# Row products and maxima 13 slots ahead of the transposed products, where they ran 16 ahead

## The diff under test

A constant `AHEAD = 13` says by how many slots the row products and their maxima run ahead of the transposed products; before it was two quads, 16 slots. The split of a quad's maxima, their turn and their copy come three slots later in the slots of the quad before. The start does 13 slots of row products instead of 16 before the first iteration, and the last full iteration does three more. `_banks` works out other banks for this order, and some sums at the start use `o_bank` instead of two of the shared banks.

```diff
@@ -60,6 +60,7 @@
 K_BLOCKS = ((0, 2, 2), (1, 1, 1))
 PV_SLOTS = (0, 2, 4, 6)
 TILES = 16 * QUADS
+AHEAD = 13
 
 
 
@@ -94,7 +95,7 @@
     _place(V_AT[_h], "pre", "V", _h)
 for _k in range(QUADS):
     _place(8 * _k + 1, "att", "OT", _k)
-    _place(8 * _k + 2, "att", "MT", _k)
+    _place(8 * _k + 5, "att", "MT", _k)
 for _n in range(2):
     _place(AT_AT[_n], "post", "AT", _n)
     _place(OP_AT[_n], "post", "OP", _n)
@@ -107,7 +108,7 @@
 
 
 LAST_JOBS = {}
-for _t, _jobs in JOBS.items():
+for _t, _jobs in sorted(JOBS.items()):
     for _cat, _name, _n in _jobs:
         _t2 = {"A": 35 + 2 * _n, "B": 37 + 2 * _n, "DN": 14 + _n}.get(_name, _t)
         LAST_JOBS.setdefault(_t2, []).append((_cat, _name, _n))
@@ -121,8 +122,6 @@
 ORDER = [job for t in sorted(JOBS) for job in JOBS[t]]
 HELD = {"S": 1.0, "ST": 0.9, "OT": 1.5, "MT": 1.4, "X1T": 1.6, "QK": 1.4, "V": 1.4, "AT": 2.5, "OP": 1.5, "X2T": 2.5, "A": 2.5,
         "B": 1.5, "DN": 1.5}
-POOL_OF = {}
-SHARED = (0, 1, 2, 3, 4, 5, 6)
 
 
 def _banks():
@@ -132,10 +131,10 @@
         bank = {}
         for t in range(8 * QUADS):
             k, m = t // 8, t % 8
-            items = ([("S", 16 * ((k + 2) % QUADS) + 2 * m + j) for j in range(2)] + [("ST", 16 * k + 2 * m + j) for j in range(2)]
+            items = ([("S", (2 * (t + AHEAD) + j) % TILES) for j in range(2)] + [("ST", 16 * k + 2 * m + j) for j in range(2)]
                      + [job[1:] for job in JOBS.get(t, ())])
             for name, n in items:
-                x = min(POOL_OF.get(name, SHARED), key=lambda x: free[x])
+                x = min(range(7), key=lambda x: free[x])
                 bank[name, n] = x
                 free[x] = t + HELD[name] + (0.4 * (n % 2) if name in ("S", "ST") else 0)
         free = [f - 8 * QUADS for f in free]
@@ -605,10 +604,11 @@
             def iteration(i, att, pre, post, down):
                 for t in range(8 * QUADS):
                     k, m = t // 8, t % 8
-                    if k + 2 < QUADS and att:
-                        scores(i, k + 2, m)
-                    if k + 2 >= QUADS and pre:
-                        scores(i + 1, k + 2 - QUADS, m)
+                    u = t + AHEAD
+                    if u < 8 * QUADS and att:
+                        scores(i, u // 8, u % 8)
+                    if u >= 8 * QUADS and pre:
+                        scores(i + 1, u // 8 - QUADS, u % 8)
                     if att:
                         transposed_scores(i, k, m)
                     if m in PV_SLOTS and (att if k else post):
@@ -625,14 +625,14 @@
 
             pe.wait_ge(qk_abs, 1)
             for c in range(EC):
-                mm = pe.matmul(banks[2][:, :], ones[:, :], raw[:, c, :], start=(c == 0), stop=(c == EC - 1))
+                mm = pe.matmul(o_bank[:, :], ones[:, :], raw[:, c, :], start=(c == 0), stop=(c == EC - 1))
             mm.then_inc(qk_sum_ready, 1)
             for j in range(4):
                 pe.wait_ge(qk_split, 2 if j < 2 else 4)
                 dense("QK", j, 0)
 
             pe.wait_ge(abs_done, 6)
-            pe.matmul(banks[3][:, 0:5], ones[:, :], abs_sums[:, 0:5], start=True, stop=True).then_inc(scale_ready, 1)
+            pe.matmul(o_bank[:, 0:5], ones[:, :], abs_sums[:, 0:5], start=True, stop=True).then_inc(scale_ready, 1)
             pe.wait_ge(vo_split, 2)
             for h in range(2):
                 dense("V", h, 0)
@@ -640,8 +640,8 @@
             for m in range(SLOTS):
                 scores(0, 0, m)
             dense("MT", 0, 0)
-            for m in range(SLOTS):
-                scores(0, 1, m)
+            for u in range(SLOTS, AHEAD):
+                scores(0, u // 8, u % 8)
             iteration(0, True, True, False, False)
             pe.wait_ge(vo_split, 4)
             pe.wait_ge(ternary, 3)
@@ -728,7 +728,7 @@
             def iteration(i, att, pre, post, down):
                 for t in range(8 * QUADS):
                     k, m = t // 8, t % 8
-                    if m == 3 and (att if k < 7 else pre):
+                    if m == 6 and (att if k < 7 else pre):
                         copy_max_rows(*job_batch("att", "MT", k, i))
                     if m == 7 and (att if k else post):
                         copy_o(*((i, k - 1) if k else (i - 1, QUADS - 1)))
@@ -881,9 +881,9 @@
                     k, m = t // 8, t % 8
                     if att if k < 7 else pre:
                         b, q = job_batch("att", "MT", k, i)
-                        if m == 0:
+                        if m == 3:
                             split_max_high(b, q)
-                        if m == 1:
+                        if m == 4:
                             split_max_low(b, q)
                     if m == 2 and (att if k >= 2 else post):
                         out_recip(*job_batch("att", "OT", k, i))
@@ -926,10 +926,11 @@
                         ln_stats_written(0, i + 1)
                     if t == LN2_AT[1] - 1 and post:
                         ln_stats_written(1, i - 1)
-                    if k + 2 < QUADS and att:
-                        row_maxima(i, k + 2, m)
-                    if k + 2 >= QUADS and pre:
-                        row_maxima(i + 1, k + 2 - QUADS, m)
+                    u = t + AHEAD
+                    if u < 8 * QUADS and att:
+                        row_maxima(i, u // 8, u % 8)
+                    if u >= 8 * QUADS and pre:
+                        row_maxima(i + 1, u // 8 - QUADS, u % 8)
 
 
             dve.memset(ones[:, :], 1.0).then_inc(consts, 1)
@@ -961,7 +962,7 @@
                 xh_low(0, c)
             dve.wait_ge(ld_w["qk"], 16)
             dve.wait_ge(qk_sum_ready, 1)
-            dve.tensor_reduce(qk_l1[:, :], banks[2][:, :].rearrange("p (s n) -> p s n", s=2), AX.X, ALU.max).then_inc(qk_unit, 1)
+            dve.tensor_reduce(qk_l1[:, :], o_bank[:, :].rearrange("p (s n) -> p s n", s=2), AX.X, ALU.max).then_inc(qk_unit, 1)
             dve.wait_ge(qk_unit, 1)
             dve.tensor_scalar(unscale[:, 2:4], qk_l1[:, :], 1.0 / ROW_SUM, FLOOR, ALU.mult, ALU.max).then_inc(qk_unit, 1)
             dve.wait_ge(qk_unit, 2)
@@ -1013,7 +1014,7 @@
                 dve.tensor_tensor(parts[:, 1, 1, a, :], v, parts[:, 1, 0, a, :], ALU.subtract).then_inc(first_rope, 1)
 
             dve.wait_ge(scale_ready, 1)
-            dve.tensor_scalar(unscale[:, 0:2], banks[3][:, 3:5], 1.0 / HALF_SUM, FLOOR, ALU.mult, ALU.max).then_inc(vo_unit, 1)
+            dve.tensor_scalar(unscale[:, 0:2], o_bank[:, 3:5], 1.0 / HALF_SUM, FLOOR, ALU.mult, ALU.max).then_inc(vo_unit, 1)
             dve.wait_ge(vo_unit, 1)
             dve.reciprocal(upscale[:, 0:2], unscale[:, 0:2]).then_inc(vo_unit, 1)
             dve.wait_ge(vo_unit, 2)
@@ -1025,7 +1026,7 @@
             dve.wait_ge(lam_done, 1)
             dve.tensor_tensor(neg_lam[:, :], neg_lam[:, :], lam_e[:, 0:1], ALU.subtract).then_inc(lam_done, 1)
 
-            dve.tensor_scalar(scales[:, :], banks[3][:, 0:3], 1.0 / (HIDDEN * E), None, ALU.mult).then_inc(setup, 1)
+            dve.tensor_scalar(scales[:, :], o_bank[:, 0:3], 1.0 / (HIDDEN * E), None, ALU.mult).then_inc(setup, 1)
             dve.wait_ge(setup, 1)
             dve.tensor_scalar(half[:, :], scales[:, :], 0.5, None, ALU.mult).then_inc(setup, 1)
             dve.tensor_scalar(neg_half[:, :], scales[:, :], -0.5, None, ALU.mult).then_inc(setup, 1)
@@ -1050,8 +1051,8 @@
                 row_maxima(0, 0, m)
             split_max_high(0, 0)
             split_max_low(0, 0)
-            for m in range(SLOTS):
-                row_maxima(0, 1, m)
+            for u in range(SLOTS, AHEAD):
+                row_maxima(0, u // 8, u % 8)
             iteration(0, True, True, False, False)
             iteration(1, True, True, True, False)
             for i in range(2, B - 1):
```

## What the kernel has to compute

```python
q = _rope_interleaved((x @ Wq.T).reshape(b, t, 2 * H, HD), cos, sin)
k = _rope_interleaved((x @ Wk.T).reshape(b, t, 2 * H, HD), cos, sin)
v = (x @ Wv.T).reshape(b, t, H, 2 * HD)
p1 = softmax(q1 @ k1.T * scale)          # max over each row is taken off before exp
p2 = softmax(q2 @ k2.T * scale)
attn = p1 @ v - lam * (p2 @ v)
attn = attn * rsqrt(mean(attn * attn) + EPS) * gamma * (1.0 - LAMBDA_INIT)
x = x + attn.reshape(b, t, -1) @ Wo.T
x = x + (silu(ln(x) @ w1q.T) * (ln(x) @ w3q.T)) @ w2q.T
```

## Baseline

| | |
|---|---|
| time, median of 3 runs | 1026.04 us (1023.96 to 1026.95) |
| profiled execution, its own time | 1024.97 us |
| its span in the trace | 1023.1 us |
| TensorE busy | 865.9 us, 85% |
| VectorE busy | 871.8 us, 85%, of it 647.1 us row maxima (1024 of 682 ns) |
| ScalarE busy | 731.9 us, 72%, of it 559.4 us exponentials (1024 of 600 ns) |
| GpSimd busy | 605.3 us, 59% |
| granted TensorE clock, mean | 0.942 |

### One profiled run, no edit

The page is one execution under the profiler, slowest core; times in us unless marked ns, Lnnn a source line. Parts: engine busy times, 40 slices in busy tenths (PEclk is TensorE's granted clock), DMA queues, the critical chain, the costliest instruction groups (busy, mean ns, idle before and its releaser), DMA issues. The chain is left out here.

```text
span 1023.1 us, 18254 instructions
## 1 busy us (share of the span) xinstructions
PE 865.9 (85%) x6150; PEld 323.5 (32%) x6150; DVE 871.8 (85%) x1658; ACT 731.9 (72%) x1379; POOL 605.3 (59%) x1110
## 2 busy tenths in 40 slices
PE   4249888988998898988998899988998899989947
PEld 2102222233243333332343333433242323333234
DVE  4998799989987999889987999889987999999224
ACT  2117788878867888778877788778877888778703
POOL 1103854786548854686557855686557855456642
PEclk9657899999999999999999999999998999999978
DMA  6310112011020112002020012002020111000000
GB/s 188 112 53 2 55 62 74 2 57 59 12 83 33 36 49 74 22 33 74 22 84 33 32 52 74 23 32 74 22 80 18 51 53 50 25 3 2 21 21 21
DMA packets 41918, 47.93 MB, mean 47 GB/s; under 512 B 3894, under 2 KB 34402, under 8 KB 41826
## 3 DMA queue, kind: packets, MB, share of 16 engines
q1 hardware_dynamic: 41826, 46.76, 14.2%
HBM read 29.45 MB, written 17.30 MB: 46 GB/s over the span
## 5 line engine op out<-in xcount | busy, mean ns | idle before, releaser
L793 DVE TENSOR_REDUCE row_max<-bank 128x1 f32<-128x512 f32 x1024 | 647.1, 682 | 41.9 <-PE bank L523 39.9
L663 ACT ACTIVATE probs<-bank 128x512 f32<-128x512 f32 x1024 | 559.4, 600 | 119.0 <-PE bank L513 112.4
L513 PE MATMUL bank<-q_stack,k_stack 32*128 32x512 f16 x1024 | 252.6, 394 | 37.8 <-DVE row_max L793 29.5
L534 PE MATMUL o_bank<-probs,v_sb 128*17 128x512 f32 x2048 | 277.6, 615 | 0.9 <-ACT o_sb L686 0.9
L523 PE MATMUL bank<-k_stack,q_stack 32*128 32x512 f16 x1024 | 216.7, 400 | 17.6 <-DVE row_max L793 13.6
L523 PEld LDWEIGHTS bank<-k_stack,q_stack 32*128 32x128 f16 x1024 | 51.3, 91 | 256.8 <-ACT probs L663 108.8
L592 PE MATMUL bank<-x2T,t 128*114 128x512 f16 x384 | 102.1, 394 | 11.7 <-DVE x2T L856 7.6
L1140 POOL TENSOR_TENSOR o_rms<-o_ms,minus_half 128x8 f32<-128x8 f32 x64 | 106.5, 1663 | 5.0
L1121 POOL TENSOR_SCALAR o_mul<-o_scaled,neg_lam 128x128 f32<-128x128 f32 x64 | 39.1, 612 | 96.0 <-DVE o_scaled L819 95.9
L1155 POOL TENSOR_TENSOR gT<-x1n,gT 114x512 f16<-114x512 f32 x48 | 55.6, 1158 | 66.8 <-ACT gT L726 66.4
L513 PEld LDWEIGHTS bank<-q_stack,k_stack 32*128 32x128 f16 x1024 | 63.3, 91 | 99.8 <-DVE row_max L793 55.7
(11 more groups left out here) (119 smaller groups left out, 1002.7 us busy)
## 6 DMA issues: line engine op xcount, KB each, us to landing
q_stack<-stack_q SPq DMA_DIRECT2D x64, 128.0 KB, 2.2
k_stack<-stack_k SPq DMA_DIRECT2D x64, 128.0 KB, 2.3
x_pre<-in_x SPq DMA_DIRECT2D x8, 512.0 KB, 4.1
stack_q<-parts SPq DMA_DIRECT2D x8, 512.0 KB, 2.7
stack_k<-parts SPq DMA_DIRECT2D x8, 512.0 KB, 3.2
q_stack<-max_rows SPq DMA_DIRECT2D x256, 2.0 KB
x_res<-in_x SPq DMA_DIRECT2D x8, 512.0 KB, 3.9
out<-x SPq DMA_DIRECT2D x8, 512.0 KB, 2.9
```

Of the source, the lines that this page charges most:

```text
L513: pe.matmul(bank[:, :], k_stack[rows, q, chunk * P:chunk * P + P], q_stack[rows, q, :], start=True, stop=True).then_inc(st_ready, 1)
L534: mm = pe.matmul(o_bank[32 * slot:32 * slot + VD + 1, :], v_sb[:, b % 2, c, head, :], probs[:, q % 2, c, slot, :], start=(c == 0), stop=(c ...
L663: act.activation(probs[:, q % 2, chunk, 2 * pair + j, :], banks[BANK["ST", 16 * q + n]][:, :], ACT.Exp, scale=exp_unit).then_inc(exp_done, 1)
L793: dve.tensor_reduce(row_max[:, q % 2, m // 2, max_slot(m, j):max_slot(m, j) + 1], banks[BANK["S", 16 * q + 2 * m + j]][:, :], AX.X, ALU.ma ...
```

## Timing with the edit

New time over old: 1.0616, so slower.

| | before | after |
|---|---|---|
| time, median | 1026.09 us | 1088.88 us (1083.19 to 1098.99) |
| ratio, with its 95% interval | | 1.0616 (1.0537 to 1.0695) |
| span of the profiled execution | 1023.1 us | 1083.4 us |
| TensorE busy | 865.9 us | 928.9 us |
| VectorE busy | 871.8 us | 865.2 us |

The account below looks back on a forecast made before the run. VectorE was taken to set the pace in the steady stretch (109.28 of 121 us). 3.6 us gained at the start, less at most 1.2 us at the end, with most waiting hidden, gave 1022.5 us, range 1014 to 1046.

Parts of the forecast that it names:

- Six maxima fewer before the first slot: At the start, ten maxima stay of 16, at about 0.60 us each, so all that follows comes 3.6 us earlier.
- The landing: Before a quad's transposed products: the fourth transfer lands at 500.85, products stand at 499.09, TensorE held up to 1.7 us.
- In longer slots the landing is in time: Outside the dense stretch, where slots are longer, the transfers land in time; no hold was counted there.
- VectorE has four maxima queued: While TensorE is held in a dense stretch, VectorE has about 2.6 us of queued work, hiding most of it.
- the hold: TensorE's wait for the transfers of maxima, up to 1.7 us per quad in a dense stretch, mostly taken as hidden.
- the strongest way to the other side: TensorE's wait isn't hidden: 0.5 us in each of 60 quads, less the start's gain, 1053 us; chance of slower 0.34.
- No instruction changes its size: Whole kernel: the change only moves three slots of row products and maxima from the start to the last full iteration.

## Looking back

### Why the prediction was wrong

The main cause of the 62.8 us is that the maxima reach `q_stack` too late. A quad's first transposed products can't start until four small transfers have landed, and with the turn three slots later they land after TensorE has come there. The turn, split and copy put later by themselves, with the lead left at 16 slots and the map of banks that follows, cost 44.1 us (1070.52 against 1026.42 us). The same kernel, on the same map of banks, with two transfers in place of four took 1025.51 us.

The second cause is the odd lead. It makes a slot's row products and transposed products use the same 32-row groups of TensorE. Taking the pairs of row products in the other order alone, in the kernel before, brings this about and took 1039.64 us, 13.2 us more. In the changed kernel the same swap undoes it and gives back 18.7 us. The two causes by themselves add up to 57.3 us of the 62.8; where the other 5.5 us come from is not shown.

Point by point:

1. *Six maxima fewer before the first slot, 3.6 us earlier.* Nearly so at the start: ScalarE's first exponentials (L663) came 2.91 us earlier:

```profile
73.19 2.22 ACT L663 ACTIVATE probs<-bank 128x512 f32<-128x512 f32 x4 [9.19 <-PE bank L513]
```

```profile
70.28 2.22 ACT L663 ACTIVATE probs<-bank 128x512 f32<-128x512 f32 x4 [6.40 <-PE bank L512]
```

The first is before, the second after. It was not worth that at the end. With row groups apart and two transfers, lead 13 took 1030.30 us and lead 16 took 1025.51 us.

2. *The landing: in the trace of before the fourth of a quad's transfers starts near 498.65 and would land 2.2 us later, up to 1.7 us after TensorE is there.* The mechanism was right, and the landing was a little quicker. In the changed kernel the issues run from 507.61 to 510.02 and the products start at 511.12, about 1.7 us after the last issue began (four issues in 2.41 us, so 0.6 us each). TensorE stood 0.40 us there, and 26.0 us in 37 waits over the execution, 0.70 us each.

3. *In longer slots the landing is in time.* This failed. The prediction took one dense stretch with feed-forward work for the tightest. The first iteration has no feed-forward work to fill the two slots in which the transfers run, and there TensorE stood up to 2.41 us, and 10.8 of its 26.0 us in all. This is the changed kernel (L533 are the value products):

```profile
157.21 0.39 PE L512 MATMUL bank<-q_stack,k_stack 32*128 32x512 f16 x2 [2.41 <-DMA q_stack<-max_rows]
157.53 1.05 PE L533 MATMUL o_bank<-probs,v_sb 128*17 128x512 f32 x8
...
161.45 1.91 PE L533 MATMUL o_bank<-probs,v_sb 128*17 128x512 f32 x8
```

The eight value products right behind the wait still take 1.05 us, the next eight 1.91: the clock fell to its lower level. In the stretch from 140 to 160 us the granted clock was 0.79 after the change and 1.00 before, and from 160 to 180 it was 0.78 and 1.00. The first two lines are after, the next two before:

```profile
140.00:160.00 20.00, 15.29 (x89) 3.63 (x90) 13.55 (x25) 11.63 (x23) 5.50 (x13) 0.79 0.23 67
160.00:180.00 20.00, 16.85 (x103) 3.46 (x101) 14.79 (x30) 13.15 (x26) 7.64 (x19) 0.78 0.05 14
```

```profile
140.00:160.00 20.00, 18.62 (x138) 5.22 (x138) 19.81 (x39) 17.69 (x34) 10.04 (x23) 1.00 0.18 54
160.00:180.00 20.00, 17.27 (x135) 5.78 (x131) 18.37 (x42) 16.61 (x32) 6.46 (x17) 1.00 0.28 81
```

In the kernel with the late turn and two transfers the granted clock was 1.00 in both stretches. So here a wait was paid twice, once standing and once in the slow work behind it. The Trainium skill, TensorE: Matmul & The Clock Gate, section "HAM oscillation — how this bites in real kernels", describes this pattern, in which waits for transfers let the clock fall, so that the work behind them starts slow. This trace agrees, with the 1.05 and 1.91 us above.

The first iteration lost the most of any, but not most of the whole: from its first transposed product to that of the second it took 117.0 us against 100.5 before, 16.5 us more. The other seven lost 46.7 us together, 5.4 to 8.0 us each, with the cost of the odd lead in it. With the late turn alone it was 13.8 us in the first and 31.5 us in the others.

4. *VectorE has four maxima queued, so most of the hold is hidden.* This is the step that set the sign: it put the hold at nothing in the sum, and it failed. In the quad of point 2 VectorE (L793 are its row maxima) had caught up in the changed kernel. It stood 0.24 us for the row products that TensorE did just ahead of the hold, then had two maxima to do and not four, and stood again 0.20 us for the pair behind the hold:

```profile
510.75 1.29 DVE L793 TENSOR_REDUCE row_max<-bank 128x1 f32<-128x512 f32 x2 [0.24 <-PE bank L522]
...
512.84 1.29 DVE L793 TENSOR_REDUCE row_max<-bank 128x1 f32<-128x512 f32 x2 [0.20 <-PE bank L522]
```

With the late turn alone VectorE waited 72.7 us for row products, against 39.9 before, and ScalarE 181.4 us for transposed products, against 112.4. Every engine runs its list in order, so the products that stand behind the wait in TensorE's list come late too, for both engines; here the next row products came at 512.42. The prediction named this hold as the strongest way to the other side, at 0.5 us in each of 60 quads; 44.1 us over 64 quads is 0.69 us.

5. *No instruction changes its size.* True of each, but the prediction did not ask which run side by side, and so had no term for the second cause. The transposed pair started 0.01 us after the row pair before, and 0.22 us after it with the odd lead. The Trainium skill, TensorE: Matmul & The Clock Gate, section "Why this matters for your kernels", says that small matmuls at distinct multiples of 32 partitions land in distinct row groups and run at once. This trace agrees for the even lead, with 0.01 us between the pairs. In 512 slots 0.22 us would be 113 us; 13 to 19 us reached the time, and the rest, it seems, fell into waits that were there before; that was not tried by itself.

### What to carry to other kernels

When a step of a chain is moved later, follow it to its consumer in the stretch where the slots are shortest, not where they look busiest, and count an in-order engine's wait as lost unless the trace shows that all its consumers have work for that long. Where matmuls use a part of the rows, a schedule's offset also decides which of them meet on the same row group, so check the parity of index expressions before an offset is changed. When a late transfer holds things up, fewer issues can be worth more than an earlier start: two strided transfers in place of four gave back 45 us with the late turn (1070.52 to 1025.51 us), and the earlier start was worth at most the 2.91 us seen at the start.

### What the runs showed of the hardware

- Four transfers of 2 KB, issued one after the other from one queue, take 2.41 us to issue; two with a step of 32 partitions, with the same bytes in all, take 1.06 us.
- In the first iteration, where waits on the maxima reached 2.41 us, the granted clock fell to 0.78 over a stretch of 20 us; it was 1.00 there before.
- A pair of matmuls of 32 rows and 512 columns on row groups in use started 0.22 us after the other pair, on free ones 0.01 us.
